# Three softmax attentions of a four-layer block: inputs loaded a stage ahead, a set-up over five banks, and a new order of the work in a step

## The chip, the cores and the metric

The kernel runs on one core of one Trainium2 chip. The metric is the device time of one execution in microseconds (us), the lower the better. Five engines work in parallel, each through its own list of instructions in order: PE (TensorE, matrix products, with its weight loads shown apart as PEld), DVE (VectorE), ACT (ScalarE), POOL (GpSimd) and SP (SyncE, which issues transfers here). They wait for each other through counting semaphores.

## What is computed

Four layers of a gated cross-attention block over x of 32 tiles of 128 tokens by 256 values, each with an attention against a context of the same shape and then a feed-forward network. Cut to what the change touches:

```python
x = x + tanh(g_xattn[0]) * xattn0(layernorm(x), ctx, ctx, ...)   # rotary tables, biases
x = x + tanh(g_ffn[0])   * ffn0(layernorm(x), ...)               # 8 routed experts + a shared one
x = x + tanh(g_xattn[1]) * xattn1(ctx, ctx, layernorm(x), ...)   # biases, no rotary tables
x = x + tanh(g_ffn[1])   * ffn1(layernorm(x), ...)               # dense
x = x + tanh(g_xattn[2]) * xattn2(layernorm(x), ctx, ctx, ...)   # relative bias and mask, no biases
...                                                              # ffn2, xattn3 (not softmax), ffn3

# one softmax attention, per tile of 128 tokens, 16 heads of 16 values:
q = q_in @ Wq + bq;  k = ctx @ Wk + bk;  v = ctx @ Wv + bv
q = q * cos + rotate_half(q) * sin       # xattn0 only, k likewise
p = softmax(q @ k.T / 4 (+ rel_bias, mask in xattn2))
out = (p @ v) @ Wo + bo
```

## The kernel before, in words

x stays in SBUF (`x_sb`) through all stages. The three softmax attentions are three calls of one function, named a0, a1 and a2 here after the prefix of their semaphores; the trace calls the buffers of all three `a_...`. Each call ends in a barrier, so stages don't overlap.

Inside a call the 32 tiles form 8 chunks of four. What a chunk needs of its context and of the normalised x is projected in *units*, each one bank of PSUM (`a_ps`, 128x512 values): x0 and x1 turn the normalised x, k0 and k1 project keys, q0 and q1 queries, v0 and v1 values; a0 has p0 to p3 (queries and keys of one tile side by side) and t0 to t3 (the rotated ones turned back) in place of k and q. Each unit is read out by ACT, by DVE or by both before the next one may use the bank. The units of chunk c+1 are spread over the four steps of chunk c by the table `plan`; those of chunk 0 run before the first step (`order0`).

A *step* handles tile u. PE writes the scores of 16 heads into four banks `s_ps` (`scores`, L784; in a2 `masked`, L770, first puts the mask there). DVE takes each bank's maxima (`shift`, L471; in a2 16 instructions of L475 that also add the relative bias). ACT takes the exponentials bank by bank (`exponents`, L642). PE turns them (`p_turn`, L794, into the two banks `pT_ps`), ACT or DVE copies the turned ones to SBUF (`pT_out`), and PE weighs the values (`weigh`) into `o_ps`. Beside that POOL folds the exponentials (`halve` L369 twice, `quarter` L375 and L379), DVE sums them (`sums` L483, `reciprocals` L490), POOL widens the result (`widen` L385) and PE turns it (`rec_turn` L815) into `rT_ps`. ACT copies `o_ps` (`o_out`, L595), DVE multiplies the two (`oT_out` L502), PE projects the product (`out_project`) and DVE adds it to x (`residual` L508). `o_ps`, `rT_ps` and `y_ps` are halves of one bank, `oy_ps`; matrix products of units, weighing and output projection all carry L696, and are told apart by their operands.

The order is written out by hand in one loop per engine over u. Three things of it matter. PE runs the scores of tile u+1 ahead of the weighing of tile u-1: `weigh(u-1)` stands at the end of loop round u, and `out_project` and `residual` in that round handle tile u-2. The layer norm of the next chunk (`stats`, `means`, `norm` on DVE, `rstd_of` on POOL) is spread over rounds too. And all inputs of a call are requested at its start by SP: context chunk 0, `wkv`, `wq`, `wo`, bias rows, rotary tables, and in a2 the mask and the 1 MB relative bias; DVE waits for all the small tables at once.

The set-up stage of the program (L1375 and on) loads x, fills the 13 x 387 KB of `slot_rows` with padding for the routed experts, and ends only when all of it has landed.

Of the kernel before, what the change touches and what calls it, by code (L numbers as in the profile page):

```python
# [5 lines left out]
F32 = mybir.dt.float32  # L6
# [27 lines left out]
def dense_ffn(nc, phase, x, ident, neg_half, eps, gate, w1, b1_cols, w2, b2_rows, F, e4m3):  # L34
# [5 lines left out]
    with ExitStack() as ctx:  # L40
# [24 lines left out]
        @block.sync  # L65
        def _(sp):
            sp.dma_start(b1_sb[:, :], b1_cols).then_inc(s["weights"], 16)  # L67
            sp.dma_start(b2_sb[:, :], b2_rows).then_inc(s["weights"], 16)  # L68
            sp.dma_start(w1_sb[:, :, :], w1).then_inc(s["weights"], 16)  # L69
            sp.dma_start(w2_in[:, :, :], w2).then_inc(s["weights"], 16)  # L70

# [131 lines left out]
def softmax_attention(nc, phase, c, x, gate, ctxT, w_q, w_kv, w_o, biases=None, rope=None, rel=None, mask=None):  # L203
# [3 lines left out]
    with ExitStack() as ctx:  # L207
# [6 lines left out]
        wq_sb = sb("wq", [P, KD, D])  # L214
        wkv_sb = sb("wkv", [P, KD, 2 * D])
        wo_sb = sb("wo", [P, KD, D])
        pair_mask = sb("pair_mask", [P, 2])
        pair_bit = sb("pair_bit", [P, 2], I32)
        if biases:
            bo_sb = sb("bo", [P, D])  # L220
            bv_col = sb("bv_col", [P, KD])
            bv_wide = sb("bv_wide", [P, KD, P])
            gb = sb("gb", [P, D])
            if rope:
                bqk_sb = sb("bqk", [P, 2 * H, HD])
# [21 lines left out]
        xT = sb("xT", [P, KD, CT * P])  # L247
# [21 lines left out]
        s = named_semaphores(nc, ctx, phase, "weights tables ctx_in0 ctx_in1 zeros pair consts bias_row stats means var_eps rstd xn xb "  # L269
# [3 lines left out]
        n_tables = (2 if rope else 0) + (3 if biases else 0) + (2 if rel is not None else 0)  # L273
# [19 lines left out]

        def stats_at(u):

            ch = (u + 11) // 4
            return (CT * ch + (u + 11) % 4,) if 1 <= ch < NCH else ()

        def norms_at(u):

            ch, r = (u + 7) // 4, (u + 7) % 4
            return tuple(CT * ch + j for j in ((0,), (1,), (2, 3), ())[r]) if 1 <= ch < NCH else ()

        def rstd_at(u):
            ch, r = (u + 8) // 4, (u + 8) % 4
            return ch if r == 0 and 1 <= ch < NCH else None
# [2124 lines left out]
```

## Time and profile before

| | us |
|---|---|
| median of 3 runs (lowest, highest) | 2918.92 (2914.99, 2926.32) |
| the profiled execution | 2922.33 |
| its span, first to last instruction | 2920.6 |

| stage | stretch, us | length |
|---|---|---|
| set-up | 0 to 37.86 | 37.86 |
| a0: start to first scores, to last scores, to the end | 37.86, 88.28, 481.20, 499.20 | 50.42 + 392.92 + 18.00 |
| ffn0 with routing and experts | 499.2 to 1115.36 | 616.2 |
| a1, likewise | 1115.36, 1151.31, 1430.65, 1450.20 | 35.95 + 279.34 + 19.55 |
| ffn1 | 1450.2 to 1692.08 | 241.9 |
| a2, likewise | 1692.08, 1738.93, 2050.18, 2069.0 | 46.85 + 311.25 + 18.82 |
| ffn2, attention 3, ffn3 | 2069 to 2920.6 | 851.6 |

How to read it: the three attentions take 1173.1 us of the span, about 40%. The change leaves the other stages as they are, except for what is loaded in their background. The profile's busy tenths over the whole span say little here; the stretches between two `scores` groups, stage by stage, say what a step costs.

### The profile page before, as it was taken

Reading aid. Unit: us, or ns where it says so; the run is one execution under the profiler, and the core shown is the slowest. Engines: PE = TensorE matmul, PEld = TensorE weight load, DVE = VectorE, ACT = ScalarE, POOL = GpSimd, SP = SyncE. Lnnn points to the kernel's source line nnn. Section 1 sums busy time; section 2 is a strip of 40 time slices with the busy share of each in tenths; the row PEclk is TensorE's granted clock in tenths of the full one; section 3 lists DMA queues with packets and bytes.
Section 4 is the critical chain, followed back from the end, with each engine's and each line's share of the span. In section 5 each row is a group of like instructions: output and inputs, shape, how many; then the busy total and the mean of one; then the engine's idle time right before and its main releaser. Section 6 shows DMA issues by size and latency. Waiting matters only on the chain. (4 is left out here: it accounts for less than half of the span.)

```text
span 2920.6 us, 40350 instructions
## 1 busy us (share of the span) xinstructions
PE 2214.3 (76%) x12940; PEld 1459.7 (50%) x12941; DVE 1226.9 (42%) x3708; ACT 1054.1 (36%) x2773; POOL 1001.1 (34%) x1008
## 2 busy tenths in 40 slices
PE   2677776789259984999799959998631689858797
PEld 1465564445135552666567635666311456547554
DVE  1555654665101114666522136665456001055443
ACT  0355555111013322776522217777300222134332
POOL 1566665332401112666400015455300223217400
PEclk9788888899679997999899979999755899975699
DMA  5000000000141113000000020000030333233101
GB/s 162 15 8 9 16 1 27 0 0 0 58 192 37 42 30 96 16 16 9 32 0 0 0 58 16 9 16 2 1 117 0 131 87 89 55 117 103 46 0 58
DMA packets 82768, 122.04 MB, mean 42 GB/s; under 512 B 12044, under 2 KB 66095, under 8 KB 79024
## 3 DMA queue, kind: packets, MB, share of 16 engines
q1 hardware_dynamic: 72768, 103.06, 10.9%
q0 software_dynamic: 9552, 16.95, 2.6%
q8 instruction: 87, 1.43, 0.2%
q14 instruction: 73, 0.60, 0.1%
q10 hardware_dynamic: 288, 0.00, 0.0%
HBM read 89.42 MB, written 31.48 MB: 41 GB/s over the span
## 5 line engine op out<-in xcount | busy, mean ns | idle before, releaser
L642 ACT ACTIVATE a_p<-a_s_ps,a_negm 128x128 f32<-128x128 f32 x1536 | 450.0, 431 | 290.9 <-DVE a_negm L471 209.0
L794 PE MATMUL a_pT_ps<-c_ident,a_p 128*128 128x128 f32 x1536 | 224.9, 280 | 22.7 <-ACT a_pT L595 14.2
L369 POOL TENSOR_TENSOR a_fold<-a_p 128x512 f32<-128x512 f32 x192 | 240.6, 1269 | 0.1
L160 PE MATMUL f_h_ps<-f_xT,f_w 128*128 128x512 f32 x512 | 226.2, 600 | 9.0 <-DVE f_w2q L112 4.7
L794 PEld LDWEIGHTS a_pT_ps<-c_ident,a_p 128*128 128x128 f32 x1536 | 173.7, 142 | 77.3 <-issue 40.3
L471 DVE TENSOR_REDUCE a_negm<-a_s_ps 128x4 f32<-128x512 f32 x256 | 166.1, 682 | 61.9 <-PE a_s_ps L784 61.7
L595 ACT ACTIVATE a_pT<-a_pT_ps 128x512 f32<-128x512 f32 x288 | 188.8, 686 | 5.8 <-PE a_pT_ps L794 5.7
L696 PE MATMUL a_a_ps<-a_wkv,a_cT 128*128 128x256 f32 x512 | 142.1, 419 | 55.7 <-DVE a_kM L463 32.9
L137 ACT ACTIVATE f_h<-f_h_ps,f_b 128x512 f32<-128x512 f32 (+1 forms) x128 | 88.0, 688 | 256.2 <-PE f_h_ps L160 256.2
L475 DVE CUSTOM_DVE_ANT_0 a_s_ps<-a_s_ps,a_rel 128x128 f32<-128x128 f32 x512 | 130.2, 328 | 76.3 <-PE a_s_ps L784 76.3
L160 PEld LDWEIGHTS f_h_ps<-f_xT,f_w 128*128 128x128 f32 x512 | 98.0, 193 | 127.2 <-issue 126.8
L696 PEld LDWEIGHTS a_a_ps<-a_wkv,a_cT 128*128 128x128 f32 x512 | 98.5, 206 | 79.6 <-DVE a_kM L463 36.9
L385 POOL COPY a_wide<-a_rec 128x256 f32<-128x256 f32 x96 | 38.1, 396 | 290.3 <-DVE a_rec L490 290.3
L1250 DVE SCALAR_TENSOR_TENSOR ro_h<-ro_u_ps,ro_xs,ro_sg 128x512 f32<-128x512 f32 x39 | 29.3, 751 | 247.4 <-PE ro_u_ps L1311 247.4
L101 DVE TENSOR_TENSOR f_y<-f_y_ps,f_b 128x256 f32<-128x256 f32 x64 | 27.0, 422 | 239.1 <-PE f_y_ps L175 239.1
L1240 POOL DMA_INDIRECT routed<-ro_y,ro_xs x39 | 38.3, 983 | 252.5 <-DVE ro_y L1255 252.5
L375 POOL TENSOR_TENSOR a_fold<-a_fold 128x512 f32<-128x512 f32 x96 | 121.7, 1268 | 7.5
L784 PE MATMUL a_s_ps<-a_kM,a_qT 32*128 32x256 f32 x1536 | 122.3, 437 | 1.3 <-ACT a_qT L608 0.8
L1842 PE MATMUL ce_h_ps<-ce_xT,ce_w 128*128 128x512 f32 x256 | 114.8, 602 | 8.8 <-ACT ce_xT L1813 5.9
L1802 DVE TENSOR_TENSOR ce_y<-ce_y_ps,ce_b 128x256 f32<-128x256 f32 x32 | 13.6, 425 | 255.5 <-PE ce_y_ps L1853 255.5
L1853 PE MATMUL ce_y_ps<-ce_w,ce_h 128*128 128x256 f32 x512 | 119.6, 397 | 0.0
L696 PE MATMUL a_oy_ps<-a_pT,a_vp 128*32 128x128 f32 x3072 | 112.4, 291 | 0.0
(351 smaller groups left out, 4446.5 us busy)
## 6 DMA issues: line engine op xcount, KB each, us to landing
ce_w<-in_f_w SPq DMA_DIRECT2D x16, 1024.0 KB, 7.5
a_cT<-in_ctxT SPq DMA_DIRECT2D x16, 512.0 KB, 4.0
ga_nm<-neg_max_dram SPq DMA_DIRECT2D x64, 128.0 KB, 3.1
slot_rows<-pad SPq DMA_DIRECT2D x13, 387.0 KB, 10.5
ro_xs<-slot_rows SPq DMA_DIRECT2D x39, 129.0 KB, 2.1
rows_dram<-rows SPq DMA_DIRECT2D x4, 1056.0 KB, 12.0
x_sb<-in_x SPq DMA_DIRECT2D x4, 1024.0 KB, 11.6
ro_wg<-in_f_gate SPq DMA_DIRECT2D x1, 4096.0 KB, 12.6
```

What stands on the lines that cost most here:

```text
L160: mm = nc.tensor.matmul(h_ps[:, f % 2, :], w1_sb[:, k, f * P:(f + 1) * P], xT[:, k, :], start=(k == 0), stop=(k == KD - 1))
L369: G_.tensor_tensor(fold1[:, two, :, :], p[:, u % 2, two, :, 0:S // 2], p[:, u % 2, two, :, S // 2:S], ALU.add).then_inc(s["fold1"], 1)
L375: G_.tensor_tensor(fold2[:, :, :, :], fold1[:, :, :, 0:S // 4], fold1[:, :, :, S // 4:S // 2], ALU.add).then_inc(s["fold2"], 1)
L471: V.tensor_reduce(negm[:, u % 2, i, :], s_ps[:, i, :, :], AX.X, ALU.max, negate=True).then_inc(s["negm"], 1)
L475: r = V.tensor_tensor_reduce(out=s_ps[:, i, a, :], in0=s_ps[:, i, a, :], in1=rel_sb[:, head, :], op0=ALU.add, op1=ALU.min, scale=-1.0, sca ...
L595: return nc.scalar.activation(out, in_, ACT.Copy)
L642: e = nc.scalar.activation(p[:, u % 2, i, a, :], s_ps[:, i, a, :], ACT.Exp, scale=(1.0 if rel is None else -1.0), bias=negm[:, u % 2, i, a ...
L696: return nc.tensor.matmul(out, lhsT, rhs, start=(k == 0), stop=(k == n - 1))
L784: last = nc.tensor.matmul(s_ps[:, i, 2 * j:2 * j + 2, :], qT[rows, ch % 2, j, cols], kM[rows, ch % 2, j, :, cols], start=(rel is None), st ...
L794: last = nc.tensor.transpose(pT_ps[:, i % 2, a, :], p[:, u % 2, i, a, :], ident[:, :])
L1842: mm = nc.tensor.matmul(h_ps[:, f % 2, :], w1_sb[:, par, k, f * P:(f + 1) * P], xT[:, k, :], start=(k == 0), stop=(k == KD - 1))
L1853: mm = nc.tensor.matmul(y_ps[:, j % 2, 0:D], h[:, f, j * P:(j + 1) * P], w2_sb[:, par, f, :], start=(f == 0), stop=(f == K2 - 1))
```

## The change

**Inputs.** A class `AttentionInputs` holds one permanent set of buffers (`in_sb_...`) for weights, the first context chunk, bias rows, tables, relative bias and mask. They are filled a stage ahead: those of a0 in the set-up, between the first quarter of x and the other three; those of a1 at the start of the routed experts, behind the first three weight loads; those of a2 in ffn1, behind its weights. The set-up no longer waits for x (DVE's statistics wait for a quarter of x each time) nor for the padding (the routing stage waits for it).

```diff
+            load_x(0)
+            prefetch(sp)
+            for q in range(1, 4):
+                load_x(q)
             sp.wait_ge(s["pad"], 2)
...
-                sp.wait_ge(s["pad_out"], 16 * (N_SLOT_TILES // 3))
-            sp.wait_ge(s["x_in"], 64)
```

**Set-up of a chunk 0.** Its units run round five banks, the four of the scores and `a_ps`, so that a unit's read-out no longer holds up the next. In a0 only t0 comes ahead of the first scores; t1, t2 and two units of chunk 1 go into the first step. Layer norms run a chunk ahead (`xT` is doubled, `rc` and `rs` are four deep).

```diff
-            plan = (("x0", "x1", "p0", None), ("v0", "t0", "p1", None), ("v1", "t1", "p2", None), ("p3", "t2", None, "t3"))
-            order0 = ["v0", "v1", "x0", "x1", "p0", "p1", "t0", "p2", "t1", "p3", "t2", "t3"]
+            order0 = ["v0", "v1", "x0", "x1", "p0", "p1", "p2", "p3", "t0"]
+            plan = ((("p0", 0), ("t3", -1), ("v0", 0)), (("p1", 0), ("t0", 0), ("v1", 0)),
+                    (("p2", 0), ("t1", 0), ("x0", 1)), (("p3", 0), ("t2", 0), ("x1", 1)))
+            first = [(0, "t1"), (1, "x0"), (1, "x1"), (0, "t2")]
...
-            plan = (("x0", None, "k0", None), ("x1", None, "k1", None), ("q0", None, "q1", None), ("v0", None, "v1", None))
+            plan = ((("x0", 0), ("k0", 0)), (("x1", 0), ("k1", 0)), (("v0", 0), ("q0", 0)), (("v1", 0), ("q1", 0)))
```

**The order of a step.** The weighing, the turn of the reciprocals, the output projection and the residual of tile u-1 all move into round u, one round earlier for the last two. PE runs a unit between the scores and the weighing. ACT copies o behind the third group of exponentials. Behind the output projection come the second unit, `p_turn` 2, in a0 a third unit, and `p_turn` 3. DVE's sums and reciprocals of u-1 stand ahead of the first shift in a1 and a2, and between shifts in a0; POOL runs both `halve` of tile u in round u.

```diff
-            for u in range(FIRST, LAST):
-                ch, units = units_at(u)
...
+            for u in range(LAST):
+                units = units_at(u)
+                live = u < B
+                if live:
+                    scores(u)
+                if u == 0:
+                    for ch, n in first:
+                        unit(ch, n)
+                for ch, n in units[0:1]:
+                    unit(ch, n)
                 if 0 <= u - 1 < B:
-                    p_turn(u - 1, 2)
-                    p_turn(u - 1, 3)
-                unit(ch, units[0])
+                    if u == 1 and biases:
+                        pe.wait_ge(s["bias_row"], 1)
+                    weigh(u - 1)
                 if live:
                     p_turn(u, 0)
-                if 0 <= u - 2 < B:
-                    out_project(u - 2)
-                unit(ch, units[1])
+                if 0 <= u - 1 < B:
+                    rec_turn(u - 1)
                 if live:
                     p_turn(u, 1)
...
+                    out_project(u - 1)
...
-                if 0 <= u + 1 < B:
-                    scores(u + 1)
-                if 0 <= u - 1 < B:
-                    weigh(u - 1)
...
+                if t:
+                    pe.wait_ge(s["x_new"], t)
...
-                if t:
-                    pe.wait_ge(s["x_new"], t)
+                pe.wait_ge(s["o_sb"], t + 1)
```

PE in a2, a step with an x unit and a k unit, from its scores on. L740 is the x unit, `a_wkv` with `a_cT` the projection of v or k, `a_wo` the output projection, L815 `rec_turn`. Before:

```order
L784 MATMUL a_s_ps<-a_kM,a_qT 128x256 x8
L696 MATMUL a_oy_ps<-a_pT,a_vp 32x128 x16
L794 MATMUL a_pT_ps<-c_ident,a_p 128x128 x8
L740 MATMUL a_a_ps<-c_ident,a_xn 128x128 x4
L794 MATMUL a_pT_ps<-c_ident,a_p 128x128 x4
L696 MATMUL a_oy_ps<-a_wo,a_oT 128x256 x2
L794 MATMUL a_pT_ps<-c_ident,a_p 128x128 x4
L696 MATMUL a_a_ps<-a_cT,a_wkv 128x512 x2
L815 MATMUL a_oy_ps<-c_ident,a_wide 128x128 x2
L770 MATMUL a_s_ps<-a_madd,a_ident_b 128x512 x4
```

After:

```order
L872 MATMUL a_s_ps<-a_kM,a_qT 128x256 x8
L825 MATMUL a_a_ps<-c_ident,a_xn 128x128 x4
L775 MATMUL a_oy_ps<-a_pT,a_vp 32x128 x16
L882 MATMUL a_pT_ps<-c_ident,a_p 128x128 x4
L904 MATMUL a_oy_ps<-c_ident,a_wide 128x128 x2
L882 MATMUL a_pT_ps<-c_ident,a_p 128x128 x4
L775 MATMUL a_oy_ps<-in_sb_wo,a_oT 128x256 x2
L775 MATMUL a_a_ps<-in_sb_cT,in_sb_wkv 128x512 x2
L882 MATMUL a_pT_ps<-c_ident,a_p 128x128 x8
L856 MATMUL a_s_ps<-a_madd,a_ident_b 128x512 x4
```

The weighing stays behind the scores but now has a unit ahead of it, `rec_turn` has moved from the end of the round to its middle, and the output projection behind it is that of the same tile.

ACT in a1, a step with an x unit and a k or v unit. L642 and L708 are exponentials, `a_o_sb` the copy of o, `a_vp`, `a_xT` and `a_kM` units' read-outs. Before:

```order
L642 ACTIVATE a_p<-a_s_ps,a_negm 128x128 x4
L595 ACTIVATE a_o_sb<-a_oy_ps 128x256
L642 ACTIVATE a_p<-a_s_ps,a_negm 128x128 x4
L595 ACTIVATE a_pT<-a_pT_ps 128x512
L642 ACTIVATE a_p<-a_s_ps,a_negm 128x128 x4
L595 ACTIVATE a_vp<-a_a_ps 128x16x2x16
L642 ACTIVATE a_p<-a_s_ps,a_negm 128x128 x4
L595 ACTIVATE a_pT<-a_pT_ps 128x512
L595 ACTIVATE a_vp<-a_a_ps 128x16x2x16
L642 ACTIVATE a_p<-a_s_ps,a_negm 128x128 x4
```

After:

```order
L708 ACTIVATE a_p<-a_s_ps,a_negm 128x128 x12
L661 ACTIVATE a_o_sb<-a_oy_ps 128x256
L661 ACTIVATE a_xT<-a_a_ps 128x512
L708 ACTIVATE a_p<-a_s_ps,a_negm 128x128 x4
L661 ACTIVATE a_pT<-a_pT_ps 128x512
L666 ACTIVATE a_kM<-a_a_ps,a_bk_m,a_pair_mask 128x512
L661 ACTIVATE a_pT<-a_pT_ps 128x512
```

Three groups of exponentials now stand ahead of the copy of o, where one stood.

DVE in a1, a step with an x unit and a k unit. L471 and L507 are shifts, L483 and L519 the sums, L490 and L526 the reciprocals, L502 and L539 `oT_out`. Before:

```order
L471 TENSOR_REDUCE a_negm<-a_s_ps 128x4 x2
L496 COPY a_pT<-a_pT_ps 128x512
L471 TENSOR_REDUCE a_negm<-a_s_ps 128x4
L502 TENSOR_TENSOR a_oT<-a_o_sb,a_oy_ps 128x256
L471 TENSOR_REDUCE a_negm<-a_s_ps 128x4
L496 COPY a_pT<-a_pT_ps 128x512
L483 TENSOR_REDUCE a_ssum<-a_fold 128x4x2x2
L434 TENSOR_SCALAR a_xn<-x_sb,a_mv,a_rstd 128x256
L508 SCALAR_TENSOR_TENSOR x_sb<-a_oy_ps,c_gates,x_sb 128x256
L490 RECIPROCAL a_rec<-a_ssum 128x16
L421 BN_STATS a_st<-x_sb 128x6
L440 TENSOR_SCALAR a_kM<-a_a_ps,a_bqk_col,a_pair_mask 128x512
L427 BN_AGGR a_mv<-a_st 128x2
```

After:

```order
L519 TENSOR_REDUCE a_ssum<-a_fold 128x4x2x2
L526 RECIPROCAL a_rec<-a_ssum 128x16
L507 TENSOR_REDUCE a_negm<-a_s_ps 128x4 x4
L539 TENSOR_TENSOR a_oT<-a_o_sb,a_oy_ps 128x256
L483 COPY a_xT<-a_a_ps 128x512
L532 COPY a_pT<-a_pT_ps 128x512
L545 SCALAR_TENSOR_TENSOR x_sb<-a_oy_ps,c_gates,x_sb 128x256
L532 COPY a_pT<-a_pT_ps 128x512
L457 BN_STATS a_st<-x_sb 128x6
L476 TENSOR_SCALAR a_kM<-a_a_ps,in_sb_bqk_col,a_pair_mask 128x512
L463 BN_AGGR a_mv<-a_st 128x2
```

The sums and reciprocals have moved from behind the shifts to ahead of them, and `oT_out` from between the shifts to behind them (in a2 ahead of the last).

## Rows read from the trace of the kernel before

**Rows 1.** The page's first line.
```profile
span 2920.6 us, 40350 instructions
```

**Rows 2.** Windows by stretch: length, busy us by engine, granted clock, DMA share, GB/s.
```profile
core 0: us, PE busy (x) PEld busy (x) DVE busy (x) ACT busy (x) POOL busy (x), PEclk, DMA share, GB/s
...
37.86:88.28 50.42, 26.51 (x76) 18.01 (x76) 13.73 (x38) 4.04 (x9) 14.79 (x11) 0.88 0.18 60
88.28:481.20 392.92, 299.22 (x2593) 228.58 (x2592) 222.13 (x477) 214.49 (x695) 247.28 (x253) 0.86 0.03 8
...
1115.36:1151.31 35.95, 18.75 (x45) 8.59 (x45) 12.81 (x41) 4.76 (x8) 10.22 (x11) 0.74 0.25 78
1151.31:1430.65 279.34, 252.68 (x2368) 177.13 (x2368) 184.33 (x390) 201.97 (x636) 171.40 (x189) 0.96 0.04 11
1430.65:1450.20 19.55, 13.03 (x153) 9.05 (x152) 7.88 (x17) 6.89 (x23) 9.30 (x10) 0.85 0.00 1
1692.08:1738.93 46.85, 17.60 (x44) 7.82 (x44) 12.67 (x38) 4.36 (x7) 5.88 (x5) 0.71 0.44 90
1738.93:2050.18 311.25, 279.99 (x2493) 184.69 (x2492) 196.16 (x1197) 226.66 (x696) 154.93 (x164) 0.98 0.03 10
```

**Rows 3.** The line that issues the padding: ns min/median/max, first and last start.
```profile
L1389 SPq DMA_DIRECT2D slot_rows<-pad x13: 972/1253/2987, 8.9 to 26.3; - x13
```

**Rows 4.** Timeline of the starts of a0 and a2: start, length, instruction, [idle before <-releaser].
```profile
37.87 3.51 POOL L387 MEMSET a_vp<- 128x4096 f32 x1 [33.97 <-POOLq L1375]
...
50.18 3.78 PE L696 MATMUL a_a_ps<-a_wkv,a_cT 128*128 128x256 f32 x8 [1.48 <-DVE a_gb L542]
...
1715.49 2.29 DVE L536 TENSOR_SCALAR a_madd<-a_mask_u 128x4096 bf16<-128x4096 uint8 x1 [21.39 <-DMA a_rel<-in_a_rel]
```

**Rows 5.** Timeline of a1's last rounds, where no units run: one round.
```profile
1423.30 1.15 PE L784 MATMUL a_s_ps<-a_kM,a_qT 32*128 32x256 f32 x16
...
1424.46 1.29 DVE L471 TENSOR_REDUCE a_negm<-a_s_ps 128x4 f32<-128x512 f32 x2 [2.05 <-PE a_s_ps L784]
1425.18 1.14 ACT L642 ACTIVATE a_p<-a_s_ps,a_negm 128x128 f32<-128x128 f32 x4 [1.86 <-DVE a_negm L471]
...
1426.20 0.40 ACT L595 ACTIVATE a_o_sb<-a_oy_ps 128x256 f32<-128x256 f32 x1
...
1427.28 0.41 DVE L502 TENSOR_TENSOR a_oT<-a_o_sb,a_oy_ps 128x256 f32<-128x256 f32 x1
...
1427.75 1.13 PE L696 MATMUL a_oy_ps<-a_wo,a_oT 128*128 128x256 f32 x4 [0.21 <-DVE a_oT L502]
```

**Rows 6.** The same timeline, the last tile's folds and sums.
```profile
1440.13 1.26 POOL L375 TENSOR_TENSOR a_fold<-a_fold 128x512 f32<-128x512 f32 x1
...
1441.47 0.73 POOL L379 TENSOR_TENSOR a_fold<-a_fold 128x256 f32<-128x256 f32 x1
...
1442.23 0.42 DVE L483 TENSOR_REDUCE a_ssum<-a_fold 128x16 f32<-128x256 f32 x1 [1.50 <-POOL a_fold L379]
```

**Rows 7.** Timeline of a1: a v unit on PE, a key read-out on DVE.
```profile
1267.17 1.88 PE L696 MATMUL a_a_ps<-a_cT,a_wkv 128*128 128x512 f32 x4
...
1242.01 0.79 DVE L440 TENSOR_SCALAR a_kM<-a_a_ps,a_bqk_col,a_pair_mask 128x512 f32<-128x512 f32 x1
```

**Rows 8.** Timeline of a2: first biased shift and first exponentials behind it.
```profile
1750.42 0.30 DVE L475 CUSTOM_DVE_ANT_0 a_s_ps<-a_s_ps,a_rel 128x128 f32<-128x128 f32 x1 [0.36 <-PE a_s_ps L784]
...
1751.56 1.14 ACT L642 ACTIVATE a_p<-a_s_ps,a_negm 128x128 f32<-128x128 f32 x4 [2.37 <-DVE a_negm L475]
```

**Rows 9.** Timeline of a0 on DVE: the first of a unit's three rotations.
```profile
244.94 0.69 DVE L456 TENSOR_TENSOR a_rc<-a_a_ps,a_cos 128x512 f32<-128x512 f32 x1
```

**Rows 10.** Timelines of PE behind idle time: a0 once, a1 twice.
```profile
272.35 0.63 PE L761 MATMUL a_a_ps<-c_ident,a_rc 128*128 128x128 f32 x4 [1.82 <-POOL a_rc L362]
...
1242.33 0.44 PE L815 MATMUL a_oy_ps<-c_ident,a_wide 128*128 128x128 f32 x2 [2.11 <-POOL a_wide L385]
...
1242.69 1.74 PE L784 MATMUL a_s_ps<-a_kM,a_qT 32*128 32x256 f32 x16
```

More of the change, by code:

```diff
@@ new lines, in softmax_attention, with number, bank, bank_of @@
+        sequence = [(0, n) for n in order0] + first + [v for u in range(B) for v in units_at(u)]
+        place = {v: i + 1 for i, v in enumerate(sequence)}
+        def number(ch, n):
+            return place[(ch, n)]
+        def bank(ch, n):
+            i = place[(ch, n)] - 1
+            return a_ps[:, :] if i >= len(order0) or i % 5 == 4 else s_ps[:, i % 5, :, :].rearrange("p a s -> p (a s)")
+        def bank_of(i):
+            return 4 if i >= len(order0) else i % 5
+        ahead = 2 if rope else 0
@@ L576, in _ @@
                 if 0 <= u - 1 < B:
[L577 removed]
+                    residual(u - 1)
+                for ch, n in units[1:2]:
+                    if rope:
+                        work(ch, n)
+                if live and dve_turns(2):
+                    pT_out(u, 2)
                 for t in norms_at(u):
                     norm(t)
[L580 to L584 removed]
                 for t in stats_at(u):
+                    if x_in and t % 8 == 0:
+                        dve.wait_ge(x_in[t // 8], 16)
                     stats(t)
[L587 removed]
+                for ch, n in units[1:2]:
+                    if not rope:
+                        work(ch, n)
                 for t in stats_at(u):
                     means(t)
[L590 removed]
+                for ch, n in units[2:3]:
+                    work(ch, n)
         @block.scalar
@@ L674, in _ @@
+            for n in order0:
+                if n == "v0":
+                    act.wait_ge(s["zeros"], 1)
+                work(0, n)
+            for u in range(LAST):
+                units = units_at(u)
+                live = u < B
                 if live:
                     exponents(u, 0)
-                pT_out(u - 1, 2)
-                if 0 <= u - 2 < B:
-                    o_out(u - 2)
+                if u == 0:
+                    for ch, n in first[0:2]:
+                        work(ch, n)
@@ new lines, in _ @@
+                if u == 0:
+                    for ch, n in first[2:4]:
+                        work(ch, n)
+                for ch, n in units[0:1]:
+                    work(ch, n)
+                if live:
+                    if not dve_turns(0):
+                        pT_out(u, 0)
+                    exponents(u, 3)
+                    pT_out(u, 1)
+                for ch, n in units[1:2]:
+                    if rope:
+                        work(ch, n)
+                if live:
+                    pT_out(u, 2)
@@ L693, in _ @@
+                for ch, n in units[1:2]:
+                    if not rope:
+                        work(ch, n)
+                for ch, n in units[2:3]:
+                    work(ch, n)
+                if live:
+                    pT_out(u, 3)
         @block.tensor
```

479 lines of the change are left out of this document (262 added, 217 removed).

## The prediction

> **What bounds the kernel now.** I read the page's head first for the span, 2920.6 us [rows 1]. Busy shares over all stages can't be turned into a price, so next I cut the three attentions into windows [rows 2]: from a stage's start to its first scores, from first to last scores, and the drain. Two things stand out. The starts, 50.4, 36.0 and 46.9 us, hold little work: PE is busy for 26.5, 18.8 and 17.6 us, much of it at half clock. And the loops differ: 31 intervals between scores take 392.9 us in a0 (12.7 each, clock 0.86), 279.3 in a1 (9.0, clock 0.96) and 311.3 in a2 (10.0, clock 0.98). In a1 and a2 PE is busy for 90% of the loop, so **PE's own work bounds these two**. In a0 it is 76%: there a chain of read-outs through the one bank `a_ps` does. Last I read the timeline of a round without units [rows 5], where the chain of one step stands free of other work.
>
> **Stage starts.** a0. The set-up ends when its padding has landed [rows 3]: the last of 13 issues starts at 26.3. They are held back by the queue (1.45 us apart; 387 KB each, so 267 GB/s). The new set-up ends with the last issue, at 27.7, but some 1.95 MB of inputs now go ahead of the padding and x: about 6 us at that rate, so a0 begins at 33.5 instead of 37.9. From there the walk to the first scores is POOL's 3.51 us memset [rows 4], the variances, four norms and rotary bias rows, the x turns read out (11.2), four p units (between 1.9 and 3.8 each, by clock [rows 4, 7]) with rotations, and t0: 23.4. First scores at 57 instead of 88.3: **-31**. The units were serial behind `a_ps` before; five banks take that away.
> a1 and a2 have nothing to wait for from memory: memset and variances 4.8, norms to 6.2, x0 and x1 to 9.3, q0 and q1 with read-outs to 17.1 and 17.7. Before it was 35.95, and 46.85 where DVE sat idle for 21.39 us until the relative bias had landed [rows 4]. **-19 and -29**. The drains (a1's is 19.55 [rows 2]) are a round shorter, since the residual follows one round earlier: -3, -4, -2.
> The same bytes are loaded in earlier stages; in the routed experts they follow three weight loads on SP. I take 1 us, between 0 and 5.
>
> **The step in a0.** From the scores' start, with durations of [rows 5]: first shift at 1.16, exponentials at 1.88, then each group 1.02 behind the last, so the copy of o, behind three groups, starts at 4.94 and takes 0.40; `rec_turn` (0.44 [rows 10]) to 5.84, `oT_out` (0.41) to 6.28, rotations (0.69 [rows 9] and two halves, 1.3 together) to 7.6; the t unit may then use the bank (0.6), ACT and DVE read it to 9.5, the v unit (1.88, 1.73 to the next [rows 7]) runs to 11.3, `p_turn` 3 to 11.84. With an x unit (0.45) instead of v it is 10.5. Mean 11.2, against 13.2 for a round with units before (392.9 less 3 rounds of 7.4, over 28). Loop: 28 rounds x 11.2 = 313, 3 rounds of 8, 8 for the extra units of the first: 345 against 393, **-48**. Gaps on PE stay under 1 us by this walk. a0 in all: -31 - 48 - 3 = **-82**.
>
> **The step in a1.** Up to the turn of the reciprocals it is the same: from the first shift exponentials at 0.72, copy of o at 3.78, done and handed on at 4.23, `rec_turn` to 4.70, `oT_out` 5.17, output projection to 6.14 [rows 5]; the second unit to 7.87, `p_turn` 2 to 8.50; DVE copies it (0.6), does statistics and the key read-out (0.79 [rows 7]) or two norms, to 10.25. Before the next shift stand, new there, sums and reciprocals of the tile (0.42 and 0.2 [rows 6], where they ended in the shadow of PE before): 10.87. PE alone would be through with its chain at 9.8, so **DVE's order sets the round**. Rounds without units: copy of o, exponentials 3, `halve`, `quarter` (1.26 and 0.73 [rows 6]), sums: 9.3, where it was 7.35. Loop: first round 7.7, 27 x 10.87, 3 x 9.28 = 329.0 against 279.3: **+50**. a1 in all: -19 + 50 - 4 = **+27**.
> What was hidden before: the copy of o stood behind one group of exponentials and was two tiles late, so nobody waited; now three groups and the copy lie ahead of `rec_turn`, `oT_out`, output projection, and every later turn of exponentials is queued behind these on PE.
>
> **The step in a2.** There are two loops. `oT_out` stands ahead of the fourth bank's shift: the biased shift of a bank takes 1.14 to its exponentials [rows 8]. Exponentials from 1.14, copy of o done at 4.65, `rec_turn` 5.09, `oT_out` 5.46, fourth shift to 6.60, fourth exponentials to 7.74, then POOL: second `halve` to 9.12, `quarter` to 11.19 (1.27, 0.73 [rows 6]), sums and reciprocals, which stand ahead of the next first shift, to **11.84**. This needs no unit, so it holds for all rounds: 9.6 + 30 x 11.84 = 364.8 against 311.3: **+54**. a2 in all: -29 + 54 - 2 = **+22**.
>
> **The clock.** By these walks PE waits twice per round in a1 and a2: some 1.5 us ahead of a turn, which takes 0.45, and 1.8 ahead of `rec_turn` in rounds with an x unit. The trace of before has such places. Behind an idle 2.11 the scores took 1.74 instead of 1.15, half clock (1.2 of 2.4 GHz); behind an idle 1.82 in a0 the turn took 0.63, full clock [rows 10, 5]. I take 9 of the 14 rounds with an x unit in a1 and 7 in a2 as tripped, 1.5 and 1.3 us each: +13 and +9, between 0 and 76.
> The Trainium skill (TensorE: Matmul & The Clock Gate, HAM oscillation — how this bites in real kernels) says that where a wait stands between short bursts, the array falls to half clock again for every burst. The trace agrees in part: 2.11 us of idle time brought half clock and 1.82 did not. By that rule every round would pay, which is the third case below.
>
> **Sum** against the profiled execution: -82 + 27 + 22 + 22 + 1 = -10 (-9.6 unrounded), 2922.3 to 2912.7. The profiled execution is 3.4 above the median of the runs, so **2909**.
>
> **Rivals.**
> *The clock stays full* in a1 and a2: for it, the 1.82 us idle that did no harm; against it, 2.11 that did. Then 22 less: 2887.
> *The clock falls in every round* with or without an x unit (the other side). Place: PE ahead of `rec_turn`. Price: 1.5 us in 27 rounds of a1 (40) and 1.2 in 30 of a2 (36), 76 for the 22 of the forecast: 2963. It decides from about 0.8 us of mean loss per round; the forecast has 0.4. For it: the waits come in pairs with little work between; against it: the second unit, 1.73 us, and weighing with projection keep PE busy for the other two thirds of the round.
> *a0's round is longer* than 11.2, at 12.2: ACT does six copies and four groups in a v round (8.0 us by sums) and the bank's read-outs wait behind these. 28 more: 2937.
> *The new order runs at PE's sum* (9.4 and 10.0 a round in a1 and a2) because DVE's and POOL's late work slips into cover that I don't see: 117 less: 2792. Against it: sums ahead of shifts is a strict order on DVE, and POOL's folds can't start before the last exponentials.
> That the change doesn't do what it says would leave a0 as it is; the order on each engine excludes it for the steps, and the starts could only lose part of their gain if loads are late.
>
> **How the numbers follow.** Forecast 0.40; clock full 0.22; clock down in every round 0.15; a0 longer 0.10; PE's sum 0.05; others 0.08. The forecast's own range is 2890 to 2930, from the bounds of starts (10 us each way) and clock. The range for 8 in 10 reaches over full clock and a longer a0 down to 2870 and up to 2962. A measurement of this kernel tells about 0.5% (14.6 us) from no change, so faster is under 2904.3 and slower over 2933.5. Of the forecast's 0.40, 0.12 lie below, 0.21 within, 0.07 above; clock full gives 0.20 faster and 0.02 within; the every-round case is slower; a0 longer is half slower, half within; PE's sum is faster; of the others 0.06 are faster, 0.02 within. Faster 0.43, same 0.30, slower 0.27.
>
> **What would show it.** Windows of the changed kernel: first scores of a0 near 57, of a1 and a2 some 17 to 18 us behind their start; mean interval 11.2 in a0, 10.9 and 11.8 in a1 and a2; granted clock in a0's loop from 0.86 to near 1, in a1 and a2 down to 0.9 or less. In the timeline DVE's sums of a2 should be released by POOL's last fold, and PE should wait for DVE's `oT` and for ACT's `o_sb` every round. The prediction fails in its main step if a1's and a2's rounds stay under 10 us, that is if DVE's first shift of a round isn't held by the sums ahead of it; and in a0 if the v unit doesn't wait for the read-out of t.

## The result: 5.4% slower, and the profile after

| | before | after |
|---|---|---|
| median, us (lowest, highest) | 2922.62 (2914.99, 2926.39) | 3080.43 (3078.02, 3087.57) |
| ratio to before, 95% interval | | 1.0543 (1.0514 to 1.0572) |
| span of the profiled execution | 2920.6 | 3085.4 |

The forecast was 2909 with a range of 2870 to 2962. The changed kernel is 158 us slower than the one before, and 118 us over the upper end of the range.

The windows of the changed kernel, cut at the same events as [rows 2]; columns as there. First the set-up, then for a0, a1 and a2 the stretch to the first scores, the loop and the drain.

```profile
0.00:34.73 34.73, 0.00 (x0) 0.01 (x1) 0.71 (x2) 1.49 (x2) 3.18 (x23) 1.00 0.97 282
34.73:58.25 23.52, 16.34 (x64) 13.45 (x65) 19.23 (x49) 2.54 (x5) 11.58 (x10) 0.93 0.45 110
58.25:451.78 393.53, 305.19 (x2648) 223.66 (x2649) 225.08 (x469) 226.18 (x701) 255.56 (x258) 0.91 0.03 8
451.78:468.88 17.10, 10.89 (x109) 7.72 (x108) 6.00 (x13) 7.39 (x23) 5.32 (x6) 0.79 0.01 1
1086.18:1102.42 16.24, 14.28 (x44) 8.29 (x45) 12.19 (x39) 5.12 (x8) 5.97 (x5) 0.89 0.21 66
1102.42:1499.90 397.48, 288.46 (x2413) 196.66 (x2413) 192.54 (x395) 206.28 (x637) 180.53 (x198) 0.88 0.03 8
1499.90:1515.94 16.04, 9.83 (x109) 7.16 (x108) 7.11 (x15) 6.69 (x21) 5.47 (x7) 0.89 0.00 1
1759.30:1775.43 16.13, 12.84 (x45) 7.16 (x45) 11.75 (x36) 4.36 (x7) 5.88 (x5) 1.00 0.22 66
1775.43:2207.21 431.78, 326.96 (x2538) 218.06 (x2537) 214.03 (x1201) 232.47 (x699) 157.83 (x165) 0.85 0.02 7
2207.21:2227.03 19.82, 11.49 (x109) 8.09 (x108) 7.16 (x40) 7.18 (x22) 6.60 (x8) 0.73 0.00 1
```

The 164.8 us between the two spans can be put down stretch by stretch. The first scores come 30.0 us earlier in a0 (88.28 to 58.25), 19.7 earlier after a1's start and 30.7 after a2's, which is 80 gained. The drains give 3. The loops take it all back: a0's is 0.6 longer, **a1's 118.1 and a2's 120.5**. The stages in between add 1.1, 1.5 and, behind a2, 6.8; this last stretch differs by that much among the experiments too, and I didn't pursue it.

The rounds of a loop are not alike. In a1 the starts of successive scores lie 19.5, 11.0, 13.1 and 10.9 us apart, again and again; in a0 18.0 or 20.4, 12.1, 10.8, 10.8; in a2 20.0, 11.4, 13.3, 13.2. **One round of every four is some 6 to 9 us longer than the longest of the other three.** (The first round of a0, 20.4 us, is another matter: it holds the four extra units of the set-up.) The waits of POOL name what is new. Columns: who waited, for whom, us in all, times, longest. The changed kernel:

```profile
POOL a_fold L409 <- ACT a_p L708: 315.0, 137, 10.8
...
POOL a_rstd L386 <- DVE a_mv L463: 179.1, 20, 12.4
```

The kernel before:

```profile
POOL a_wide L385 <- DVE a_rec L490: 290.3, 95, 7.0
...
POOL a_rstd L346 <- DVE a_mv L427: 144.9, 21, 37.4
```

The second wait was there before, but inside the loops it has doubled. Of the 144.9 us before, 62 are two waits in the starts of a1 and a2, where nobody needs POOL, which leaves 83; of the 179.1 now only 13 lie ahead of first scores, which leaves 166. What depends on the wait has changed too. Here is one long round of a1 in the timeline of the changed kernel.

```profile
1236.84 0.17 DVE L463 BATCH_NORM_AGGREGATE a_mv<-a_st 128x2 f32<-128x6 f32 x1
...
1237.09 0.20 POOL L386 TENSOR_TENSOR a_rstd<-a_mv,c_eps 128x4 f32<-128x4 f32 x1 [9.95 <-DVE a_mv L463]
1237.37 1.02 POOL L388 TENSOR_TENSOR a_rstd<-a_rstd,c_neg_half 128x4 f32<-128x4 f32 x1
1238.36 2.49 POOL L409 TENSOR_TENSOR a_fold<-a_p 128x512 f32<-128x512 f32 x2
...
1240.93 1.25 POOL L415 TENSOR_TENSOR a_fold<-a_fold 128x512 f32<-128x512 f32 x1
1242.26 0.73 POOL L419 TENSOR_TENSOR a_fold<-a_fold 128x256 f32<-128x256 f32 x1
...
1243.03 0.42 DVE L519 TENSOR_REDUCE a_ssum<-a_fold 128x16 f32<-128x256 f32 x1 [6.01 <-POOL a_fold L419]
...
1243.65 2.41 DVE L507 TENSOR_REDUCE a_negm<-a_s_ps 128x4 f32<-128x512 f32 x4
...
1244.31 3.21 ACT L708 ACTIVATE a_p<-a_s_ps,a_negm 128x128 f32<-128x128 f32 x12 [8.09 <-DVE a_negm L507]
```

Read it from the top. Once per chunk POOL computes the reciprocal standard deviations (`rstd_of`, L386). It needs the last of four means, and DVE makes that mean as the last thing of its round (L463 at 1236.84). POOL has sat idle for 9.95 us by then, with both `halve` of the tile (L409) queued behind, although their exponentials were long there. So the two folds, the quarter and the eighth run one after the other from 1238.36 to 1242.99, and DVE, whose sums stand ahead of the first shift now, waits 6.01 us. ACT gets its first maxima of the next tile after 8.09 us of idling.

In a0 the sums stand between the second and the third shift, and the chain is the same one, closed one shift later. One of its long rounds (20.4 us):

```profile
219.10 0.18 DVE L463 BATCH_NORM_AGGREGATE a_mv<-a_st 128x2 f32<-128x6 f32 x1
...
219.37 0.20 POOL L386 TENSOR_TENSOR a_rstd<-a_mv,c_eps 128x4 f32<-128x4 f32 x1 [6.36 <-DVE a_mv L463]
...
226.99 0.73 POOL L419 TENSOR_TENSOR a_fold<-a_fold 128x256 f32<-128x256 f32 x1
...
227.75 0.42 DVE L519 TENSOR_REDUCE a_ssum<-a_fold 128x16 f32<-128x256 f32 x1 [5.49 <-POOL a_fold L419]
...
228.81 1.14 ACT L708 ACTIVATE a_p<-a_s_ps,a_negm 128x128 f32<-128x128 f32 x4 [4.93 <-DVE a_negm L507]
```

Here the first two groups of exponentials ran in time; the third waits for the sums, and with it the copy of o and PE behind it (5.89 us).

The same instruction in a1 before, in the round that holds it there:

```profile
1232.93 0.17 DVE L427 BATCH_NORM_AGGREGATE a_mv<-a_st 128x2 f32<-128x6 f32 x1
1233.02 1.26 DVE L471 TENSOR_REDUCE a_negm<-a_s_ps 128x4 f32<-128x512 f32 x2
1233.19 0.20 POOL L346 TENSOR_TENSOR a_rstd<-a_mv,c_eps 128x4 f32<-128x4 f32 x1 [2.04 <-DVE a_mv L427]
...
1240.52 0.42 DVE L483 TENSOR_REDUCE a_ssum<-a_fold 128x16 f32<-128x256 f32 x1 [3.35 <-POOL a_fold L379]
```

The wait is there as well, 2.04 us, and it does reach the sums, 3.35 us late. But before, the shifts of the tile ran ahead of the sums (1233.02), so the next tile's exponentials were not held up.

### The profile page after: what moved, and what is told of

Read it like the earlier page. It is cut to its first block and busy times, and to the rows that moved or that the text cites. A ratio compares the mean times of both kernels' runs of the same rounds, so it can differ in the third digit from the quotient of the medians.

```text
span 3085.4 us, 40400 instructions
## 1 busy us (share of the span) xinstructions
PE 2281.6 (74%) x12940; PEld 1500.7 (49%) x12941; DVE 1258.2 (41%) x3708; ACT 1072.7 (35%) x2773; POOL 1004.8 (33%) x1008
## 5 line engine op out<-in xcount | busy, mean ns | idle before, releaser
L708 ACT ACTIVATE a_p<-a_s_ps,a_negm 128x128 f32<-128x128 f32 x1536 | 424.6, 407 | 319.5 <-DVE a_negm L507 166.0
L409 POOL TENSOR_TENSOR a_fold<-a_p 128x512 f32<-128x512 f32 x192 | 242.3, 1266 | 317.0 <-ACT a_p L708 315.0
L882 PE MATMUL a_pT_ps<-c_ident,a_p 128*128 128x128 f32 x1536 | 254.8, 302 | 114.8 <-ACT a_p L708 114.1
L882 PEld LDWEIGHTS a_pT_ps<-c_ident,a_p 128*128 128x128 f32 x1536 | 199.3, 156 | 182.2 <-ACT a_p L708 131.5
L661 ACT ACTIVATE a_pT<-a_pT_ps 128x512 f32<-128x512 f32 x288 | 177.6, 618 | 91.3 <-PE a_pT_ps L882 89.5
L507 DVE TENSOR_REDUCE a_negm<-a_s_ps 128x4 f32<-128x512 f32 x256 | 160.6, 670 | 53.5 <-PE a_s_ps L872 53.4
L904 PE MATMUL a_oy_ps<-c_ident,a_wide 128*128 128x128 f32 x192 | 46.3, 329 | 157.9 <-ACT a_o_sb L661 156.7
L775 PE MATMUL a_oy_ps<-in_sb_wo,a_oT 128*128 128x256 f32 x384 | 150.3, 530 | 10.0 <-DVE a_oT L539 2.2
L775 PE MATMUL a_a_ps<-in_sb_wkv,in_sb_cT 128*128 128x256 f32 x452 | 123.8, 414 | 16.6 <-DVE a_kM L499 11.0
L511 DVE CUSTOM_DVE_ANT_0 a_s_ps<-a_s_ps,in_sb_rel 128x128 f32<-128x128 f32 x512 | 129.7, 328 | 10.0 <-PE a_s_ps L872 9.9
L539 DVE TENSOR_TENSOR a_oT<-a_o_sb,a_oy_ps 128x256 f32<-128x256 f32 x96 | 40.5, 422 | 210.1 <-ACT a_o_sb L661 197.5
L1908 DVE TENSOR_TENSOR ce_y<-ce_y_ps,ce_b 128x256 f32<-128x256 f32 x32 | 13.6, 425 | 259.2 <-PE ce_y_ps L1959 259.2
L872 PE MATMUL a_s_ps<-a_kM,a_qT 32*128 32x256 f32 x1536 | 110.3, 401 | 4.6 <-DVE a_kM L499 3.5
## 6 DMA issues: line engine op xcount, KB each, us to landing
ro_wg<-in_f_gate SPq DMA_DIRECT2D x1, 4096.0 KB, 12.6
```

The costliest lines, as they stand in the source:

```text
L409: G_.tensor_tensor(fold1[:, two, :, :], p[:, u % 2, two, :, 0:S // 2], p[:, u % 2, two, :, S // 2:S], ALU.add).then_inc(s["fold1"], 1)
L507: V.tensor_reduce(negm[:, u % 2, i, :], s_ps[:, i, :, :], AX.X, ALU.max, negate=True).then_inc(s["negm"], 1)
L511: r = V.tensor_tensor_reduce(out=s_ps[:, i, a, :], in0=s_ps[:, i, a, :], in1=rel_sb[:, head, :], op0=ALU.add, op1=ALU.min, scale=-1.0, sca ...
L661: return nc.scalar.activation(out, in_, ACT.Copy)
L708: e = nc.scalar.activation(p[:, u % 2, i, a, :], s_ps[:, i, a, :], ACT.Exp, scale=(1.0 if rel is None else -1.0), bias=negm[:, u % 2, i, a ...
L775: return nc.tensor.matmul(out, lhsT, rhs, start=(k == 0), stop=(k == n - 1))
```

## The experiments

Several edits were tried, alone and together. Loops in us, from first to last scores of each attention, come from each kernel's profile; medians are of four or more runs. The kernel before ran 8 to 10 us faster beside the experiments than beside the changed kernel, so a difference from the changed kernel's 3080.4 holds that much too; where it matters, the gain by the ratios to before stands beside it.

| | median | a0 loop | a1 loop | a2 loop |
|---|---|---|---|---|
| before | 2922.6, with the experiments 2912.9 to 2914.6 | 392.9 | 279.3 | 311.3 |
| changed | 3080.4 | 393.5 | 397.5 | 431.8 |
| e1: rstd a round later | 2965.8 | 357.1 | 358.1 | 390.2 |
| e2: before, rstd behind the fold | 2888.6 | 380.0 | 261.4 | 309.0 |
| e3: e1, k ahead of x | 2931.7 | 357.3 | 339.1 | 379.3 |
| e4: e1, sums between shifts | 2921.2 | 355.9 | 332.4 | 379.5 |
| e5: e1, product behind the fourth shift | 2938.9 | 357.1 | 357.4 | 370.3 |
| e6: e3, e4 and e5 together | 2866.8 | 356.0 | 309.8 | 348.7 |
| e7: e1's a0, old rounds in a1, a2 | 2787.2 | 355.9 | 265.0 | 306.7 |
| e8: e6, o a group earlier | 2788.2 | 332.0 | 286.0 | 319.5 |
| e9: e1, o a group earlier | 2840.8 | 333.7 | 313.1 | 345.2 |
| e10: e7, o a group earlier in a0 | 2764.4 | 330.3 | 264.3 | 308.8 |
| e11: changed, o a group earlier | 2953.1 | 363.8 | 356.6 | 384.2 |
| e12: e9, weighing directly behind the scores | 2841.0 | 328.5 | 317.3 | 346.3 |

**e1: is it the wait for the means?**

```diff
-                if rstd_at(u) is not None:
-                    rstd_of(rstd_at(u))
+                if rstd_at(u - 1) is not None:
+                    rstd_of(rstd_at(u - 1))
```

> The changed kernel with one edit: POOL computes the reciprocal standard deviations of a chunk one round later, at the same place of its round, so that it no longer waits there for means that DVE makes at the end of the same round, with the folds of the tile queued behind it. Theory (that wait costs one long round per chunk): the 18 rounds of 18 to 20.6 us go back to 11 or 12, 8.4 us each, 151 in all, 3080 to about 2929. Rival (the long rounds come from the chunk boundary itself, context or norms): the long rounds stay and the time is within 15 us of 3080.

Measured: 2965.8, ratio to before 1.0177 (1.0160 to 1.0194), 115 us less than the changed kernel (107 by the ratios). The long rounds that come once per chunk are gone in all three loops (36.4, 39.4 and 41.6 us less, 117 together): a0's are 12.1, 12.1, 10.8, 10.8 now, a1's 10.9, 13.1, 11.0, 12.6. The theory holds, but it had expected 151 us. There were 17 such rounds, not 18, as a0's first is still 20.2, and those of a1 and a2 came back at 12.6 and 13.3 where 11 or 12 were expected. The windows of the loops of a1 and a2 show why:

```profile
1058.21:1416.30 358.09, 283.51 (x2413) 192.40 (x2413) 192.46 (x396) 205.32 (x637) 180.97 (x198) 0.91 0.03 9
1690.82:2081.00 390.18, 317.27 (x2537) 210.55 (x2536) 214.81 (x1201) 231.99 (x699) 158.07 (x165) 0.90 0.03 8
```

PE is granted 0.91 and 0.90 there, against 0.96 and 0.98 in [rows 2]. Its timeline shows a long round of a1 (13.1 us), the next one (11.0), and the start of a later round:

```profile
1146.57 0.41 PE L904 MATMUL a_oy_ps<-c_ident,a_wide 128*128 128x128 f32 x2 [1.77 <-ACT a_o_sb L661]
...
1149.12 2.96 PE L775 MATMUL a_a_ps<-a_xT,in_sb_wq 128*128 128x512 f32 x4
...
1159.26 0.41 PE L904 MATMUL a_oy_ps<-c_ident,a_wide 128*128 128x128 f32 x2 [1.77 <-ACT a_o_sb L661]
...
1161.20 1.88 PE L775 MATMUL a_a_ps<-in_sb_cT,in_sb_wkv 128*128 128x512 f32 x4
...
1189.19 0.18 DVE L463 BATCH_NORM_AGGREGATE a_mv<-a_st 128x2 f32<-128x6 f32 x1
1189.29 0.41 DVE L519 TENSOR_REDUCE a_ssum<-a_fold 128x16 f32<-128x256 f32 x1
```

In both rounds PE waits 1.77 us for the copy of o. In the first the four 128x512 products of the second unit take 2.96 us, in the second 1.88, as in [rows 7]: part of the first lies at half clock. In a1 about every other round is of the first kind. In a2 three of four are: 19 rounds took 13.1 to 13.6 us, the fourth of each chunk 11.4, and a q unit took 2.99 us in one round and 1.88 in the next. The last two rows show the sums right behind the means; they wait for nobody now.

**e2: does the kernel before pay for this wait too?**

```diff
-                if rstd_at(u) is not None:
-                    rstd_of(rstd_at(u))
...
                 if 0 <= u < B:
                     halve(u, 0)
+                if rstd_at(u) is not None:
+                    rstd_of(rstd_at(u))
```

> The kernel before with the same thing done to it: the reciprocal standard deviations stand behind the first fold of the round, so that this fold doesn't wait for the means. POOL is idle for 4.2 (a0) and 2.0 us (a1) before them in the trace of before. Theory (in the old order the sums stand late in DVE's round, so the wait is mostly covered): 0 to 20 us faster than 2922. Rival (the rounds of 16.6 in a0 and 11.1 in a1 that hold it are long because of it): 4.5 x 7 + 2.5 x 7, some 49 us faster.

Measured: 2888.6, ratio 0.9914 (0.9896 to 0.9933), 26 us less than before by the medians of the same runs. The loops of the two profiles differ by 33: 12.9 in a0, 17.9 in a1, 2.3 in a2. The gain lies between theory and rival. The cover was partial, and the kernel before has 26 us of this to give. In a1 the granted clock of the loop also rose, from 0.96 to 0.99.

**e3: long unit ahead of the wait.**

```diff
-            plan = ((("x0", 0), ("k0", 0)), (("x1", 0), ("k1", 0)), (("v0", 0), ("q0", 0)), (("v1", 0), ("q1", 0)))
+            plan = ((("k0", 0), ("x0", 0)), (("k1", 0), ("x1", 0)), (("v0", 0), ("q0", 0)), (("v1", 0), ("q1", 0)))
```

> As e1, and in a1 and a2 the rounds with an x unit run k first, between scores and weighing, and x second, so that the long unit stands ahead of the wait for the turn of the reciprocals. Theory (idle PE ahead of that turn puts it at half clock, rounds of 13.1 against 10.9): PE waits 1.9 us less there, keeps full clock, and 28 rounds are 2 us shorter, 50 to 60 less than e1. Rival (the round is set by DVE's chain, clock or not, and only the place of the k read-out moves): within 15 us of e1.

Measured: 2931.7, 34 us less than e1 where 50 to 60 were expected, and the clock rose from 0.91 and 0.90 to 0.92 and 0.92. That is little for a theory that gives all of the gain to the clock. In a1 the rounds with k and x fell from 11.0 and 12.6 us to 9.5 to 10.0 (one in four is 11.7), but those with v and q took 11.2 to 11.4 at full clock, against 10.9 in e1, and half of them are at half clock still (12.6 and 12.7). How much of the 34 us comes from the place of the read-outs stays open.

**e4: sums between the shifts.**

```diff
-                if 0 <= u - 1 < B and not rope:
-                    sums(u - 1)
-                    reciprocals(u - 1)
...
-                if 0 <= u - 1 < B and rope:
+                if 0 <= u - 1 < B:
                     sums(u - 1)
...
-                if 0 <= u - 1 < B and rope:
+                if 0 <= u - 1 < B:
                     reciprocals(u - 1)
```

> As e1, and in a1 and a2 DVE's sums and reciprocals of the last tile stand where a0 has them, behind the second and third shift, not ahead of the first. Theory (sums ahead of the shifts put POOL's folds on the path of the next scores): a1's rounds lose 0.7 us, a2's up to 2 where they wait for the last fold, 20 to 70 less than e1 together. Rival (the loop is closed over the copy of o and the clock, not over the folds): within 15 us of e1.

Measured: 2921.2, 45 us less than e1: 25.7 in a1's loop, 10.7 in a2's. The prediction had the order of DVE as the limit of a1's round, and a round of a1 with two units at full clock goes from 10.9 to 10.35 by this.

**e5: the product behind the fourth shift in a2.**

```diff
-                if 0 <= u - 1 < B and rel is not None:
-                    oT_out(u - 1)
...
-                if 0 <= u - 1 < B and rel is None:
+                if 0 <= u - 1 < B:
                     oT_out(u - 1)
```

> As e1 (reciprocal standard deviations a round later), and in a2 the product of o with the reciprocals stands behind the fourth shift instead of ahead of it, as in a1. Theory (in a2 the fourth shift waits for the copy of o and the turn, and with it the fourth exponentials, the folds, the sums and the next first shift): the fourth exponentials start 1.9 us earlier, a2's rounds of 11.4 to 13.3 lose 1.1 to 1.9 each, 35 to 55 us in all. Rival (the half clock of the rounds sets them): within 15 us of e1.

Measured: 2938.9, 27 us less than e1, 19.9 of it in a2's loop and nothing in the two others. The mechanism is there, at half the size: three rounds of four took 13.2 to 13.4 in e1's a2 and one 11.4; here two or three of four are at 11.4 to 11.6, the others still at 12.8 to 13.3.

**e6: e3, e4 and e5 together, by their three diffs.**

> As e1 with all three edits together: k ahead of x, sums and reciprocals between the shifts, the product behind the fourth shift. If the three act on different stretches of the round they add up, 34 + 45 + 35 less than e1, about 2852. If they sit on one chain and the copy of o closes it again: 60 to 70 less than e1, about 2900.

Measured: 2866.8, 99 us less than e1; the three alone sum to 106. They add up and don't sit on one chain.

**e9: the copy of o a group earlier.**

```diff
                     exponents(u, 1)
-                    exponents(u, 2)
                 if 0 <= u - 1 < B:
                     o_out(u - 1)
+                if live:
+                    exponents(u, 2)
```

> As e1, and ACT copies o behind the second group of exponentials, not the third, in all three attentions. Theory (the copy of o starts the chain of each round: turn, product, output projection, units): 0.7 to 1.0 us less in each of 93 rounds, 60 to 90 less than e1. Rival (the third group is delayed by as much, and it is its turn and fold that the round waits for): within 15 us of e1.

Measured: 2840.8, ratio 0.9755 (0.9739 to 0.9772), **125 us less than e1**, where the theory had 60 to 90. The three loops fell by 23.4, 45.0 and 45.0 us. A round that is at full clock in both kernels lost 0.8 us in a0 (12.1 to 11.3), 1.0 in a1 (10.9 to 9.9) and 0.4 in a2 (11.4 to 11.0); over 31 rounds each that is some 70 us, an estimate. The rest goes with the clock. In a0 it was 0.97 already in e1, in a1 and a2 it rose from 0.91 and 0.90 to 0.97:

```profile
57.13:390.87 333.74, 293.81 (x2649) 212.56 (x2649) 224.16 (x469) 225.00 (x701) 253.79 (x257) 0.97 0.03 10
1035.47:1348.56 313.09, 262.79 (x2412) 181.40 (x2412) 195.48 (x395) 204.26 (x637) 179.95 (x196) 0.97 0.03 10
1623.88:1969.06 345.18, 293.49 (x2538) 193.54 (x2537) 202.30 (x1201) 231.85 (x699) 158.78 (x165) 0.97 0.03 9
```

The waits of PE show the cause. Columns as for POOL's waits above; the turn of the reciprocals in e1:

```profile
PE a_oy_ps L904 <- ACT a_o_sb L661: 129.8, 94, 1.9
```

and in e9, where it is line 905:

```profile
PE a_oy_ps L905 <- ACT a_o_sb L661: 43.8, 65, 0.7
...
PE a_oy_ps L905 <- POOL a_wide L425: 8.4, 7, 1.7
```

**e11: this edit alone on the changed kernel.**

> The changed kernel with this edit alone: o copied behind the second group, not the third; the wait for the means stays. Theory (copy of o and wait for the means are two separate losses that add): 3080 less about 110, near 2970. Rival (the wait for the means hides part of it, since rounds behind it start late anyway): 3010 or more.

Measured: 2953.1, 127 us less than the changed kernel (118 by the ratios). With e1's 115 that makes 242; e9, which has both edits, is 240 below the changed kernel (by the ratios 225 and 230). The two losses are separate.

**e12: the unit no longer between scores and weighing.**

```diff
-                for ch, n in units[0:1]:
-                    unit(ch, n)
                 if 0 <= u - 1 < B:
...
                     weigh(u - 1)
+                for ch, n in units[0:1]:
+                    unit(ch, n)
```

> e9 (reciprocal standard deviations late, o copied behind the second group) with the weighing directly behind the scores and the first unit behind the weighing, in all three attentions: the unit no longer stands between them. Theory (the unit ends before ACT asks for o, except the long ones by 0.3 us): 0 to 20 less than e9's 2841. Rival (the unit between them keeps PE from falling idle ahead of the turn of the reciprocals, or delays o): more than 20 us either way.

Measured: 2841.0 against e9's 2840.8. a0's loop is 5.2 us shorter, a1's and a2's 4.2 and 1.1 longer. With the copy of o behind the second group this part of the change costs nothing and gains nothing.

**e7, e8 and e10: what would beat both kernels.** In e7 a1 and a2 run PE, ACT, DVE and POOL in the order of the kernel before, on the new inputs and set-ups, with `rstd_of` behind the first fold; a0 is e1's. Its core on PE:

```diff
+                if not rope:
+                    if 0 <= u - 1 < B:
+                        p_turn(u - 1, 2)
+                        p_turn(u - 1, 3)
+                    for ch, n in units[0:1]:
+                        unit(ch, n)
...
+                        rec_turn(u - 1)
...
+                        scores(u + 1)
+                    if 0 <= u - 1 < B:
+                        weigh(u - 1)
```

> The changed kernel's inputs, set-ups and a0, with a1 and a2 back in the order of the kernel before, and reciprocal standard deviations a round late in a0, behind the first fold in a1 and a2. Theory (the set-ups and a0's round are gains, the new order of a1 and a2 is the loss): starts 80 less, a0's loop 36 less, a1's 18 and a2's 2 less than before, 2915 to about 2780. Rival (the old rounds owe their pace to the old set-up, or the norms a chunk ahead load them): 2830 or more.

> e6 (reciprocal standard deviations late, k ahead of x, sums between shifts, product behind the fourth shift) with o copied behind the second group of exponentials. Theory (the copy of o heads the chain of every round): e9 was 125 less than e1; here some of its clock gain is already taken by k ahead of x, so 60 to 90 less than e6's 2867, about 2790. Rival (PE's sum of 9.4 and 10 us a round is reached): not below 2835.

> e7 (a1 and a2 in the order of the kernel before) with o copied behind the second group of exponentials in a0. e9's a0 loop took 23 less than e1's: 2787 to about 2764, 5% below the kernel before. Rival (a0's gain is given back in the stage behind it): within 7 us of e7.

Measured: e7 2787.2 (0.9569 of before, 0.9553 to 0.9585), 7 us from its expectation. e8, the new order with e1 and all four reorderings, 2788.2 (0.9558, 0.9533 to 0.9583), as its theory had it. e10 **2764.4, ratio 0.9488 (0.9470 to 0.9507)**, also as expected: 5.1% below the kernel before and the fastest of all. Its loops:

```profile
57.29:387.60 330.31, 289.32 (x2648) 208.98 (x2648) 224.12 (x469) 224.91 (x701) 252.57 (x256) 0.98 0.03 9
1034.05:1298.37 264.32, 246.83 (x2368) 172.69 (x2368) 184.82 (x392) 200.59 (x636) 175.69 (x195) 0.99 0.04 12
1578.03:1886.84 308.81, 278.12 (x2493) 184.32 (x2492) 195.34 (x1199) 226.09 (x696) 155.04 (x164) 0.99 0.03 10
```

a2's loop is 306.7 in e7 and 308.8 in e10, whose code for a2 is the same; one round, the second, took 10.0 in e7 and 12.4 in e10. Loops of single profiles can be trusted to about 2 us by this.

## Why the prediction was wrong, step by step

**Stage starts: right.** Forecast -31, -19 and -29; measured -30.0, -19.7 and -30.7. a0 began at 34.7 instead of the 33.5 forecast, and the first scores came at 58.25 instead of 57. The 1.2 us lie in the set-up, whose sum has a slip: 1.95 MB at 267 GB/s are 7.3 us, not "about 6". The last issue of the padding moved by 5.2 us (26.3 to 31.5), less than either, and a0 began 3.2 us behind it, not 1.4. The walk from a0's start to its first scores was forecast at 23.4 us and took 23.5.

**Drains and prefetch:** forecast -9 and +1, measured -3.4 and +2.6. The drain of a2 grew by 1.0 where 2 less were forecast; the granted clock was 0.73 there, and no run says how much that explains. The forecast has no term for the 6.8 us behind a2.

**The step in a0: the walk was right, the loop was not.** Rounds of 12.14 and 10.80 against 11.84 and 10.5 in the forecast. But the loop took 393.5, not 345: one round of four was 18 to 20 us long. The walk follows DVE, PE and ACT, and has nothing of POOL's queue ahead of the sums. With e1's edit the loop is 357, and its granted clock 0.97, where near 1 was forecast.

**The step in a1 and a2: the named mechanisms are real, the sum missed the largest term.** a1's undisturbed rounds took 10.9 to 11.0, forecast 10.87; a2's 11.4, forecast 11.84; DVE's order (e4) and the product ahead of the fourth shift (e5) cost what separate edits give back, 45 and 27 us. The step that failed is the sentence "Before the next shift stand, new there, sums and reciprocals of the tile". It priced these two instructions at 0.6 us, as work on DVE, and took what they wait for to be POOL's folds at their usual place. I did not ask what stands ahead of these folds on POOL in each of the four kinds of round. `rstd_of` does, and waits for the end of DVE's round. DVE's end of round, POOL's folds and DVE's next start so became one chain once per chunk. By e1 that is 115 us (107 by the ratios) of the 171 by which the forecast was off. The place ahead of the first shift isn't needed for it: in a0, where the sums stand between shifts, the same wait cost 36 of these us. That moving the sums alone, with the wait left in, would shorten the long rounds was not tried.

The trace of before had a sign of it, in the row next to one I used: POOL idle for 2.04 us ahead of L346 in a1 and 4.16 in a0, each time with `halve` behind. The prediction has no word on it. In the kernel before the late place of the sums in DVE's round covered a part of this wait only; e2 shows that even there it cost 26 us. The diff doesn't touch these two lines at all, which is why a reading by changed lines passes them over.

**The clock: right in kind, too small.** Forecast +22 for a1 and a2, with only rounds with an x unit as tripped. In e1 12 of a1's 27 rounds with units were, with and without x, and each was 1.6 to 3.0 us longer than a round of its kind at full clock, 25 together; in a2 it was 19 rounds at 13.1 to 13.6 against 11.4, some 36. So the clock cost about 60 us in e1, an estimate from these rounds (in a2 no round with an x unit was at full clock, so 11.4 is that of a round without). The forecast added 22 to walks that were right at full clock in a1 and 0.4 us a round too long in a2. By loops, e1 is over the forecast by 12 in a0, 16 in a1 (358.1 against 329.0 and 13 for the clock) and 16 in a2 (390.2 against 364.8 and 9). The prediction took from the Trainium skill (TensorE: Matmul & The Clock Gate, HAM oscillation — how this bites in real kernels) that where a wait stands between short bursts, the array falls to half clock again for every burst. The trace agrees only in part: with waits of 1.77 us ahead of `rec_turn` in three of four rounds of e1's a1, two of the three fell to half clock and one kept full clock.

**The rivals.** Full clock and PE's sum did not happen. The rival of a longer a0 had 28 more; the loop was 48 over the forecast, but e1 gives 36 of them to the wait for the means, and undisturbed rounds took 11.5 on average, not 12.2. The rival on the other side, half clock in every round, had the right sign and the right place, PE ahead of `rec_turn`, but a price of 54 over the forecast where 171 were missing. No case held a round in which DVE waits for POOL and POOL for DVE, and that made the range too narrow at its upper end.

**What the copy of o costs.** The prediction said that three groups and the copy lie ahead of everything else in the round, and took that as given. e9 and e11 show that one group of it was worth 125 and 127 us, more than the wait for the means: 0.4 to 1.0 in each round at full clock, and with it the clock.

## What to carry to other kernels

When an instruction moves ahead of work that other engines wait for, follow what it waits for through the other engine's whole queue, in every kind of round, also through instructions that the diff doesn't touch. A wait of 2 us on an engine that isn't the limit is not free for good: put each one down with the work queued behind it and with what hides it, and see whether the change takes away what hides it. And where TensorE waits, price the wait twice, once as time and once as clock.

## What the runs showed of the hardware that was not expected

With PE's wait ahead of the turn of the reciprocals shortened from 1.77 us in e1 to 0.74 in e9 (three of four rounds of a1; in a2 from between 1.25 and 1.77), the granted clock of a1's loop rose from 0.91 to 0.97 and of a2's from 0.90 to 0.97. And waits of one length did not act alike: in e1's a1, the round that starts at 1139.80 and the one behind it both have 1.77 us ahead of the turn, and the second unit takes 2.96 us in the first and 1.88 in the second.
